# A gated recurrence on one core: keys in SBUF instead of PSUM, divided by beta on GpSimd

### Which function is being tuned?

```python
xp = silu(x @ W_in.T)
k_all, v_all, q_all = proj(W_k), proj(W_v), proj(W_q)
beta_all = sigmoid(proj(W_beta) + b_beta)
def step(S, inp):
    k, v, q, beta = inp
    kn = k / (norm(k) + 1e-06)
    retrieved = einsum('bhij,bhj->bhi', S, kn)
    delta = v - retrieved
    S = tanh(beta[..., None] * S + delta[..., None] * kn[..., None, :])
    Sq = einsum('bhij,bhj->bhi', S, q)
    return S, Sq * silu(Sq)
```

### What was edited?

Keys are loaded like the queries, broadcast over 32 partitions by DMA into an SBUF tile with a 33rd column, into which GpSimd places -v. GpSimd also multiplies each pair of steps' keys by beta_inv; the fused sum takes the constant -1.0 as its scalar, and `argument` takes the divided keys. The inverse of beta is 1 + exp(-z), by ScalarE. Keys and queries of all tokens are kept in one tile each, so that the halves do not wait for each other's stores, and stored in rows of 528 and 512 bytes by 16 transfers. TensorE has no part in the loop.

```diff
-        kq_in = loop([4, 2, UNROLL * GR * RN])
+        keys = loop([P, 2, UNROLL, GR, RN + 1])
+        keys_b = loop([P, UNROLL // PAIR, PAIR, GR, RN])
...
+                        sp.dma_start(keys[h * RN:(h + 1) * RN, bass.ds(it % 2, 1)].rearrange("p o t g j -> p (o t g j)"),
+                                     k_rows[h, bass.ds((it % R_ITERS) * n, n)].partition_broadcast(RN)).then_inc(in_k, 16)
...
+                def place(it):
+
+                    pool.wait_ge(in_k, it * 64 + 64)
+                    pool.tensor_copy(keys[:, bass.ds(it % 2, 1), :, :, RN].squeeze(1),
+                                     v_neg[:, bass.ds((it % R_ITERS) * UNROLL, UNROLL), :]).then_inc(v_placed, 1)
+
+                def scaled(it, k):
+
+                    at = slice(k * PAIR, (k + 1) * PAIR)
+                    rate = beta_inv[:, bass.ds((it % R_ITERS) * UNROLL + k * PAIR, PAIR), :]
+                    pool.tensor_tensor(keys_b[:, k, :, :, :].rearrange("p t g j -> p (t g) j"),
+                                       keys[:, bass.ds(it % 2, 1), at, :, 0:RN].rearrange("p o t g j -> p (o t g) j"),
+                                       rate.rearrange("p t g -> p (t g)").unsqueeze(2).broadcast_to([P, PAIR * GR, RN]),
+                                       ALU.mult).then_inc(keys_scaled, 1)
...
                         pool.tensor_tensor(qprod[:, s, :, :], hist[:, s, :, 0:RN],
                                            queries[:, bass.ds(it % 2, 1), s, :, :].squeeze(1),
                                            ALU.mult).then_inc(qp_ready, 1)
+                        if s == 0:
+                            scaled(it, 2)
+                        if s == 2:
+                            scaled(it, 3)
+                        if s == UNROLL - 2:
+                            place(it + 1)
+                            scaled(it + 1, 0)
+                        if s == UNROLL - 1:
+                            scaled(it + 1, 1)
...
-                    dv.scalar_tensor_tensor(out=spent[:, g, :], in0=hist[:, (s - 1) % UNROLL, g, :],
-                                            scalar=betas[:, s // BLOCK, 1, s % BLOCK, g:g + 1], in1=key(s, g, RN + 1),
-                                            op0=ALU.mult, op1=ALU.mult, accum_out=nd[:, g:g + 1]).then_inc(rdve, 1)
+                    dv.scalar_tensor_tensor(out=spent[:, g, :], in0=hist[:, (s - 1) % UNROLL, g, :], scalar=-1.0,
+                                            in1=key(it, s, g, RN + 1), op0=ALU.mult, op1=ALU.mult,
+                                            accum_out=nd[:, g:g + 1]).then_inc(rdve, 1)
...
-                    dv.scalar_tensor_tensor(out=arg[:, g, :], in0=key(s, g, RN), scalar=nd[:, g:g + 1],
+                    dv.scalar_tensor_tensor(out=arg[:, g, :], in0=keys_b[:, s // PAIR, s % PAIR, g, :], scalar=nd[:, g:g + 1],
                                             in1=hist[:, (s - 1) % UNROLL, g, 0:RN],
                                             op0=ALU.mult, op1=ALU.add).then_inc(arg_ready, 1)
...
-                dv.reciprocal(bi, bi).then_inc(beta_inverted, 1)
+                    act.activation(z, z, ACT.Exp, bias=beta_bias_neg[:, g:g + 1]).then_inc(beta_exp, 1)
```

More of the change, by code:

```diff
@@ L92, with build @@
 ARENA = 26852
-def build(nc, x, tables, mask, ident_in, spread_in, cols_in, W_in, W_k, W_v, W_q, W_beta, b_beta, W_out,
+def build(nc, x, tables, mask, ident_in, cols_in, W_in, W_k, W_v, W_q, W_beta, b_beta, W_out,
           Wqkv, q_scale, k_scale, Wo, W1, W2, b2, out, layers=LAYERS, phases=2):
@@ L184, in build @@
         beta_bias = rec([P, RG])
-        spread = rec([4, P])
+        beta_bias_neg = rec([P, RG])
         prep, loop = carver(rec.at[0]), carver(rec.at[0])
-        w_raw = prep([P, 11, P])
-        xT = prep([P, SLOTS * P])
         xpT = prep([P, SLOTS * P])
[L190 to L193, removed]
-        kq_in = loop([4, 2, UNROLL * GR * RN])
+        early = carver(prep.at[0])
+        w_raw = early([P, 11, P])
+        xT = early([P, SLOTS * P])
+        keys_n = prep([P, POS, P // RN, GR, RN + 1])
+        queries_n = prep([P, POS, P // RN, GR, RN])
+        ksq = prep([P, POS // 2, RH * B, RN])
+        knorm = prep([P, POS // 2, RH * B])
+        nt_r = prep([P, 3, POS // 2 * RH * B])
+        keys = loop([P, 2, UNROLL, GR, RN + 1])
         queries = loop([P, 2, UNROLL, GR, RN])
@@ L201, in build @@
         arg = loop([P, GR, RN])
-        betas = loop([P, 2, 2, BLOCK, GR])
+        betas = loop([P, 2, BLOCK, GR])
+        keys_b = loop([P, UNROLL // PAIR, PAIR, GR, RN])
         qprod = loop([P, UNROLL, GR, RN])
@@ L232, in build @@
         kq_stored = sem("kq_stored")
-        in_kq = sem("in_kq")
-        k_spread = sem("k_spread")
+        in_k = sem("in_k")
+        keys_zeroed = sem("keys_zeroed")
+        v_placed = sem("v_placed")
+        keys_scaled = sem("keys_scaled")
+        beta_exp = sem("beta_exp")
         beta_inverted = sem("beta_inverted")
@@ L282, in phase_over @@
                 eng.wait_ge(fin, 2 * ph + 1)
-        kq_dram = nc.dram_tensor("kq_dram", [2, 4, T, GR, RN], F32, kind="Internal").ap()
+        k_dram = nc.dram_tensor("k_dram", [P // RN, T, GR, RN + 1], F32, kind="Internal").ap()
+        q_dram = nc.dram_tensor("q_dram", [P // RN, T, GR, RN], F32, kind="Internal").ap()
         tail_dram = nc.dram_tensor("tail_dram", [B, WIN, 2, INNER // 2], F32, kind="Internal").ap()
@@ L288, in build @@
         PAIRS_N = UNROLL // PAIR
-        STEP = GR * RN
         S_0 = 2 + GR
-        N_PIECES = [3, SLOTS // 4, SLOTS // 4, RG * SLOTS // 4, RG * SLOTS // 4, SLOTS]
+        N_PIECES = [3, SLOTS // 4, SLOTS // 4, SLOTS, RG * SLOTS // 4, RG * SLOTS // 4]
         PIECE = [sum(N_PIECES[:n]) for n in range(len(N_PIECES) + 1)]
-        R_DMAS = 8
-        STORES = SLOTS // 2 * 2 * RG
+        R_DMAS = 7
+        STORES = 2 * POS
         block = ctx.enter_context(nc.Block())
@@ L358, in recurrence @@
                     sp.dma_start(beta_bias, b_beta.rearrange("(g h) n -> (h n) g", g=RG)).then_inc(in_r, 16)
[L359 to L369, removed]
@@ L370, in recurrence @@
-                kq_rows = kq_dram.rearrange("a h t g j -> a h (t g j)")
+                sp.wait_ge(keys_zeroed, 1)
+                for ps in range(POS):
+                    at = slice(ps * P, (ps + 1) * P)
+                    sp.wait_ge(piece_out, PIECE[3] + (ps + 1) * B)
+                    sp.dma_start(q_dram[:, at].rearrange("h t g j -> t h (g j)"),
+                                 queries_n[:, ps].rearrange("t h g j -> t h (g j)")).then_inc(kq_stored, 16)
+                    if ps % (POS // 2) == POS // 2 - 1:
+                        half = ps // (POS // 2)
+                        sp.wait_ge(kn_ready, half + 1)
+                        for pk in range(half * (POS // 2), (half + 1) * (POS // 2)):
+                            at = slice(pk * P, (pk + 1) * P)
+                            sp.dma_start(k_dram[:, at].rearrange("h t g j -> t h (g j)"),
+                                         keys_n[:, pk].rearrange("t h g j -> t h (g j)")).then_inc(kq_stored, 16)
@@ L372, in load @@
+                k_rows, q_rows = k_dram.rearrange("h t g j -> h (t g j)"), q_dram.rearrange("h t g j -> h (t g j)")
                 def load(it):
-                    cols = bass.ds((it % R_ITERS) * (UNROLL * STEP), UNROLL * STEP)
-                    sp.dma_start(kq_in[:, bass.ds(it % 2, 1), :].squeeze(1), kq_rows[0, :, cols]).then_inc(in_kq, 16)
                     for h in range(P // RN):
-                        sp.dma_start(queries[h * RN:(h + 1) * RN, bass.ds(it % 2, 1), :, :, :].rearrange("p o t g j -> p (o t g j)"),
-                                     kq_rows[1, h, cols].partition_broadcast(RN)).then_inc(in_q, 16)
@@ L378, in recurrence @@
-                sp.wait_ge(kq_stored, 16 * 2 * STORES)
+                        n = UNROLL * GR * (RN + 1)
+                        sp.dma_start(keys[h * RN:(h + 1) * RN, bass.ds(it % 2, 1)].rearrange("p o t g j -> p (o t g j)"),
+                                     k_rows[h, bass.ds((it % R_ITERS) * n, n)].partition_broadcast(RN)).then_inc(in_k, 16)
+                    for h in range(P // RN):
+                        n = UNROLL * GR * RN
+                        sp.dma_start(queries[h * RN:(h + 1) * RN, bass.ds(it % 2, 1)].rearrange("p o t g j -> p (o t g j)"),
+                                     q_rows[h, bass.ds((it % R_ITERS) * n, n)].partition_broadcast(RN)).then_inc(in_q, 16)
@@ L379, in recurrence @@
+                sp.wait_ge(kq_stored, 16 * STORES)
+                sp.wait_ge(piece_out, PIECE[6])
                 load(0)
                 with sp.Fori(0, R_ITERS) as it:
-                    sp.wait_ge(k_spread, it * PAIRS_N + PAIRS_N)
+                    sp.wait_ge(arg_ready, it * (GR * UNROLL) + START)
                     sp.wait_ge(qp_ready, it * UNROLL + (START + LAG))
-                    sp.wait_ge(in_kq, it * 16 + 16)
+                    sp.wait_ge(in_k, it * 64 + 64)
```

(96 more changed lines are left out.)

4 lines of the change are left out of this document (1 added, 3 removed).

### What did one profiled run look like?

The page is one execution under the profiler, slowest core; times in us unless marked ns, Lnnn a source line. Parts: engine busy times, 40 slices in busy tenths (PEclk is TensorE's granted clock), DMA queues, the critical chain, the costliest instruction groups (busy, mean ns, idle before and its releaser), DMA issues.

```text
span 5666.0 us, 199661 instructions
## 1 busy us (share of the span) xinstructions
PE 4420.7 (78%) x63995; PEld 2953.9 (52%) x63995; DVE 4496.4 (79%) x18096; ACT 3637.5 (64%) x8082; POOL 2753.8 (49%) x3233
## 2 busy tenths in 40 slices
PE   6998989898989835555555555579989898989898
PEld 4666666666656513333333333346666666656565
DVE  5777768676777749999999999967777676777777
ACT  4665656555656528888888888746556565556565
POOL 4555555565655503333333333345565555655554
PEclk8999999999999965555555555589999999999999
DMA  3232232323232221111111111122322323232222
GB/s 93 64 79 59 65 76 62 80 58 81 60 78 64 53 43 42 46 46 43 44 46 46 42 46 46 38 58 63 80 61 62 79 60 82 59 79 63 74 66 57
DMA packets 254776, 346.13 MB, mean 61 GB/s; under 512 B 104123, under 2 KB 127505, under 8 KB 252885
## 3 DMA queue, kind: packets, MB, share of 16 engines
q1 hardware_dynamic: 254676, 344.66, 23.8%
HBM read 133.37 MB, written 31.20 MB: 29 GB/s over the span
## 4 chain that ended last, share of the span: by engine, by line
DVE 28%; PE 16%; issue 9%; POOL 3%; SPq 2%; ACT 2%; DVEq 2%; DMA 0%; POOLq 0%; ACTq 0%
DVE arena L1124 14%; PE rings L548 5%; DVE arena L1131 5%; DVE arena L982 2%; PE psX L579 2%; POOL arena L440 2%; PE psX L611 2%; PE rings L559 2%; DVE arena L990 2%; PE psM L654 1%; PE psM L628 1%; POOL arena L500 1%; SPq L339 1%; DVE arena L1007 1%; DVEq L1123 1%
## 5 line engine op out<-in xcount | busy, mean ns | idle before, releaser
L898 ACT ACTIVATE arena<-arena 128x32 f32<-128x32 f32 x4096 | 1318.7, 322 | 271.1 <-DVE arena L1131 250.4
L548 PE MATMUL rings<-wqkv,arena 128*128 (+1 forms) x2400 | 1209.4, 621 | 187.0 <-DVE arena L982 175.5
L982 DVE TENSOR_TENSOR arena<-rings,rope_tab 128x512 f32<-128x512 f32 x1600 | 984.4, 682 | 105.4 <-ACT arena L795 85.2
L432 POOL TENSOR_TENSOR arena<-arena 128x512 f32<-128x512 f32 x788 | 975.2, 1272 | 66.7 <-DVE arena L982 66.7
L445 POOL TENSOR_TENSOR arena<-arena 128x1024 f32<-128x1024 f32 x196 | 372.8, 1902 | 1212.2 <-DVE arena L1015 1212.2
L440 POOL TENSOR_TENSOR arena<-arena 128x1024 f32<-128x1024 f32 x392 | 733.2, 1902 | 366.0 <-DVE arena L955 366.0
L500 POOL TENSOR_TENSOR arena<-arena 128x128 f32<-128x128 f32 x1024 | 440.9, 431 | 646.8 <-ACT arena L898 637.0
L548 PEld LDWEIGHTS rings<-wqkv,arena 128*128 128x128 f32 x2400 | 422.6, 193 | 627.2 <-issue 509.0
L774 ACT ACTIVATE arena<-rings 128x512 f32<-128x512 f32 x815 | 453.0, 602 | 386.9 <-PE rings L591 234.3
L795 ACT ACTIVATE arena<-rings 128x512 f32<-128x512 f32 x800 | 466.9, 598 | 344.1 <-PE rings L548 341.6
L711 PE MATMUL rings<-arena 4*128 (+1 forms) x516 | 312.9, 708 | 394.8 <-DMA arena<-kq_dram 384.4
(11 more groups left out here) (130 smaller groups left out, 7657.9 us busy)
## 6 DMA issues: line engine op xcount, KB each, us to landing
arena<-v_al SPq DMA_DIRECT2D x2744, 64.0 KB
arena<-kq_dram SPq DMA_DIRECT2D x516, 128.0 KB, 2.5
tail_dram<-v_al SPq DMA_DIRECT2D x198, 128.0 KB, 1.9
arena<-tail_dram SPq DMA_DIRECT2D x392, 64.0 KB, 2.0
wqkv<-in_ffn_Wqkv SPq DMA_DIRECT2D x13, 1536.0 KB
wo<-in_ffn_Wo SPq DMA_DIRECT2D x52, 128.0 KB
w<-in_ffn_W SPq DMA_DIRECT2D x13, 341.0 KB
kq_dram<-arena SPq DMA_DIRECT2D x64, 64.0 KB, 2.0
```

Source lines behind the costliest of these rows:

```text
L432: ins = pool.tensor_tensor(dst[:, :, a:a + h], dst[:, :, a:a + h], src[:, :, h - a:DH - a], ALU.add)
L548: pe.matmul(bank if name != "v" else bank.rearrange("p (k d) -> p k d", d=DH), xs[:, b, :], w, start=True, stop=True).then_inc(done[name, ...
L898: act.activation(hist[:, s, g, 0:RN], arg[:, g, :], ACT.Tanh, scale=betas[:, s // BLOCK, 0, s % BLOCK, g:g + 1]).then_inc(state, 1)
L982: ins = dv.tensor_tensor(dst[:, b, at:at + BANK].rearrange("p (h d) -> p h d", d=DH), src, tab, ALU.mult)
```

### How long did it take before?

| What | us |
|---|---|
| Profiled execution, its own time | 5667.8 |
| Its span | 5666.0 |
| Preparation of the recurrence (1984 to 2114 us) | 130.00 |
| Loop of the recurrence, 128 passes of 8 steps (2114 to 3660 us) | 1546.00 |
| VectorE busy in the loop | 1531.65 |
| ScalarE busy in the loop | 1313.95 |
| GpSimd busy in the loop | 522.92 |
| TensorE busy in the loop | 879.78 |

### What was expected?

VectorE was taken to bound the kernel where the change acts. At 14.3 us a pass the loop grows by 284 us; less 55 us before the loop, the kernel takes about 5900 us, range 5430 to 6150.

### Faster or slower?

Slower: a run takes 7.3% more time than it did.

The changed kernel takes 6086.0 us (median of four runs, 6082.5 to 6091.0) against 5673.4 us: a ratio of 1.0732, 95% interval 1.0714 to 1.0751. It is 413 us slower.

The account below looks back on a forecast made before the run.

Parts of the forecast that it names:

- the exclusion of the two engines: In the loop, VectorE's fused operations with two SBUF inputs may be stopped by GpSimd: 14 us a pass if half, 17 if all.
- Preparation: Before the loop, removing the 25.75 us reciprocal and replacing 64 short-row stores by 16 long-row ones saves about 55 us.
- The constant scalar: In the loop's fused sum, losing the pointer scalar saves some 0.05 us each; 32 sums give back 1.6 us per pass.
- The rival: In the loop, two SBUF inputs do not exclude GpSimd: 11.2 us a pass, 5505 us; chance of faster 0.35.
- VectorE's own 10.5: In the loop, a pass of VectorE alone, without the pointer scalars, would be near 10.5 us.
- the sum of a pass: In the loop, a pass takes 14.3 us, so the loop grows by 128 x 2.2 = 284 us.
- half of GpSimd's 7 us: In the loop, if half of GpSimd's 7 us per pass stops VectorE, a pass takes 14 us.
- the late division: At the end of a pass, the pair divided late, behind product and key placement, may cost 1 us.
- GpSimd's 7 us a pass: In the loop, with four added divisions of about 0.7 us each, GpSimd works 7 us per pass.
- GpSimd does nothing but products: In the loop of the kernel before, GpSimd has one product of 0.43 us per step and idles otherwise.

Follow-up runs that it names:

- undivided keys: The changed kernel with the arithmetic of the kernel before: pointer scalar -1/beta in the sum, undivided keys read from SBUF, no GpSimd divisions; 5899.9 us, ratio 1.0403.

### Why was the prediction right, and where its sum was off?

The main cause of the slowdown is that VectorE's two fused operations in the recurrence, the sum and the `argument`, now read both tensor inputs from SBUF and are held up while GpSimd's products and divisions read SBUF as well. In the changed kernel the operations lengthened in this way add 2.9 us to a pass, 377 us of a loop that grew by 463. Two pairs of runs show that both conditions are needed. With the key operands in PSUM and GpSimd's work whole, no operation was lengthened, and the kernel took 5630 us instead of 6086; that edit also removed an instruction with which VectorE's sequencer forms the address of the changing half of the key buffer before each sum. With that address made constant and both inputs in SBUF, cutting GpSimd's work to one of 32 columns removed the lengthening and 332 us (6179 to 5847 us), some 70 us of which are a shorter wait for a division.

- *Direction and range.* Slower by about 230 us was forecast, 5900 us with a range of 5430 to 6150; 6086 us lies in it, near its upper end. The forecast read the exclusion of the two engines from an operation with one input, 1.17 us beside GpSimd and 0.18 us without, and called it open for two inputs. It holds for two: operations of 0.18 and 0.24 us last up to 0.65 us beside a product of 0.43 or a division of 0.62 us, and end with it. The Trainium skill ("SBUF — State Buffer", section "Who interferes with whom") states that an operation of VectorE with two SBUF inputs contends with a GpSimd instruction that reads SBUF, by an exclusive lock; the trace agrees (0.65 us beside 0.62 us). It also states that with at most one SBUF input, outside VectorE's two-port performance modes, there is no such contention; with keys from PSUM the sums kept 0.18 us beside GpSimd's 0.61 us, so this agrees as well. Whether the one-input operation of 1.17 us ran in such a mode, no row shows.

- *Preparation.* About 55 us were to be saved by long store rows and by the exponential in place of the reciprocal; 61 us were.

- *The constant scalar.* 32 sums a pass were to give back 1.6 us. With keys from PSUM a pair of sum and `argument` took 0.27 us where the kernel before has 0.33, so the gain is 32 x 0.06 = 1.9 us. The mechanism was right; the gain was lost again to the exclusion.

- *The rival.* Without exclusion 5505 us and 11.2 us a pass were given. The kernel with keys in PSUM and no address instruction comes nearest to that case: 5630 us and 12.2 us a pass, faster than before by only 43 us. What the rival undersized is the division for the next pass that comes late: VectorE's wait for it alone is 1.25 us a pass in that kernel, where the rival had 0.7 us above VectorE's own 10.5.

- *The step that was off* is the sum of a pass: 14.3 us were forecast, 15.7 measured. The forecast was 10.5 us for VectorE alone, 3.5 us for exclusion (half of GpSimd's 7 us) and 0.3 us of the 1 us that the late division "may cost". In the changed kernel's trace it is about 10.3 us for VectorE alone (32 pairs of 0.28 us, four reductions of 0.33), 2.9 us of lengthened operations, 1.6 us of waits at the end of the pass (1.06 us for the division, most of the rest for ScalarE behind it) and 0.8 us of pairs that start late, together 15.6. So the exclusion was sized fairly well; that half of GpSimd's time would stop VectorE was a guess that came close. The late division was undersized: made earlier, it gave 151 us or 1.2 us a pass back (5935 us). GpSimd's 7 us a pass were about right: eight products of 0.44, four divisions of 0.62, two copies of 0.20 and one of 0.24 us make 6.6. That GpSimd does nothing but products in the kernel before, as the forecast read it, leaves out four copies of 0.20 us a pass there.

- *What was not seen* is the address instruction, 32 in a pass. With GpSimd's work cut to one of 32 columns, pairs took 0.36 us with it (5917 us) and 0.28 us without (5847 us, of which 296 us are idle stretches that the longer loop of that kernel brought). In the changed kernel itself late starts make only the 0.8 us a pass named above.

- *What stays open* is how the loss divides between the two. They overlap: the same cut in GpSimd's work was worth 169 us with the address instruction and 332 us without it. That the sequencer catches up while GpSimd stops VectorE would fit, since pairs behind a long operation or a reduction often take 0.27 us; it is argued and not shown. The run meant to separate them, keys in PSUM with the address instruction put back, took 5718 us but ran five of these instructions a pass and not 32, so it does not.

### What carries over to other kernels?

In this kernel a tile that VectorE reads together with another SBUF tile was better left in PSUM while GpSimd works on SBUF, although TensorE has to put it there: with the arithmetic of the kernel before and the keys in SBUF, the loop cost 288 us more. Work given to an "idle" engine has to be priced on the engine it excludes and at the place where it is awaited: a GpSimd that was busy for 203 of 500 us of the loop held VectorE up in every step. An operation that is much longer than its median and ends with another engine's is the sign to look for in a timeline. And where an edit is meant to put an instruction back, its trace has to show how often it runs: in the kernel with keys in PSUM and the half of their tile chosen by pass, the address instruction ran five times a pass instead of 32, so its 368 us below the changed kernel are not the price of the keys' place alone.

### What did the runs show of the hardware that was not expected?

- An address that changes by pass and step costs an instruction of VectorE's sequencer before each sum. With both inputs in SBUF and GpSimd nearly idle, pairs took 0.36 us with it and 0.28 us without; where a pair takes 0.33 us anyway (undivided keys), it does not show.
- VectorE's loop of two passes of eight steps, instead of one, stood idle for 113.9 us in 800 us, in two stretches of 2 to 3 us per round, without a wait that the profile shows. The changed kernel's loop of one pass has none. No run shows why.
- The exclusion fell on one side: GpSimd's products took 440 ns against 431 before, while VectorE's operations of 0.18 us lasted up to 0.65 us.
